# GpSimd's tree of adds ends one step earlier, VectorE sums pairs of units, and ScalarE takes over some copies

## The chip, the cores and the metric

One core of a Trainium2 chip. The metric is device microseconds (us) for one execution of the whole program; the lower, the better. Engines: TensorE (PE), VectorE (DVE), ScalarE (ACT), GpSimd (POOL) and SyncE (SP, which issues the DMAs).

## What is computed

Graph attention over 8 batches of 1024 nodes, 512 features, 16 heads of 32, with a dense adjacency matrix as bias. Cut to what matters:

```
h = relu(layernorm(x))
q, k, v = h @ Wq.T, h @ Wk.T, h @ Wv.T          (split into 16 heads)
a = q @ k.T * 512**-0.5 + 2 * adj               (per head, 1024 x 1024)
row_nonzero = any(a != 0, axis=-1)
a = where(row_nonzero, a, -inf)
p = softmax(a); p = where(isnan(p), 0, p)
y = x + (p @ v) @ Wo.T
```

The row_nonzero test is why every row of scores is also summed: GpSimd adds up the row in a tree, VectorE ends the sum, and a row whose maximum and sum are both zero is zeroed.

## The kernel before, in words

The unit of work is one head of one tile of 128 rows: scores of 128 x 1024. A batch has 128 units: 4 groups of heads (G), 8 tiles of rows (NT), 4 heads (HPG). Each engine runs a list written out by hand over slots u, one for each unit; in every slot an engine works on units at fixed distances from u. The body of a loop over batches 0 to 6 holds slots 24 to 151, ahead of it are slots 0 to 23, behind it the rest of the last batch. Engines meet at semaphores only, and each runs its list strictly in order.

What happens to unit w (S, bias, exp, T and copy are the names used below):

- **S(w)**, `scores`, L533: two matmuls of 512 columns into PSUM banks 0 and 1 or 2 and 3, by the parity of w. It waits for the bias pass of w-2, which reads the same banks.
- **bias(w)**, `bias_and_max`, L763, VectorE: one pass adds the adjacency rows and takes the row maximum, into `neg_a`, which has two buffers. It waits for S(w), for exp(w-2) and for GpSimd's first add of w-2.
- **exp(w)**, `probs`, L657, ScalarE, into `prob` (two buffers; waits for T(w-2)).
- **the tree**, GpSimd: `halve_first` L479 adds 1024 values to 512, `halve_second` L484 makes 256, `halve_last` L492 makes 128, the leaf. `sum_leaves` (L780, VectorE) then sums the leaves of four units at a time.
- **T(w)**, `turn_probs`, L543: eight transposes, four into bank 4 and four into bank 5. The first four wait for the copy of bank 4 of unit w-1, the second four for the copy of bank 5.
- **copy(w)**: ScalarE copies bank 4 (`copy_turned`, L666), VectorE bank 5 (L773), into `probT`.

Eight units make a pair of tiles (PAIR = 8). In a slot u that is a multiple of 8, TensorE runs the **burst** `times_v` (L558): 64 matmuls, probabilities times v for the eight units before, which reads `probT`. Behind it come `reciprocals` (L786 to L793, VectorE), `turn_rec` (L567), `copy_rec` (L694), `normalise` (L844), `heads_hi` (L707, ScalarE) and `heads_lo` (L848, VectorE), at fixed slots.

Order in a slot on TensorE: S(u+2), T(u), then in a burst slot S(u+3) and the burst, then `turn_rec`, then a part of a side piece. In the slot behind a burst slot no S is issued. **Side pieces** fill TensorE: projections to q and k (four matmuls of 512 columns in each of three slots, then a slot without), to v, the output projection, and, in slots 68 to 82, the transposes of the layer norm ("ln"). A finished piece is evacuated at the start of the next slot: ScalarE first (L678, L682), then VectorE (L826, L829).

Order in a slot on VectorE: the evacuation of a side piece, bias(u+2), `heads_lo` or `normalise`, in a burst slot bias(u+3), `sum_leaves`, `reciprocals`, copy(u). On ScalarE: the evacuation, exp(u+1), in a burst slot exp(u+2) as well (and in the slot behind it none), `copy_rec`, copy(u), `heads_hi`.

## Time and profile before

| | us |
|---|---|
| median of 3 runs (lowest, highest) | 3162.64 (3158.86, 3162.88) |
| the profiled execution's own time | 3164.39 |
| its span | 3162.6 |
| TensorE's mean granted clock | 0.973 |

The profile is of one execution; its page gives busy time by engine, a chain of waits that leads back from the last instruction, and the groups of instructions by line. The trace behind it answers for a stretch, a line or an engine. The rows that the prediction uses are in a section below; the times in them are from the start of the span.

### The profile page before, as it was taken

What the parts mean: (1) busy time and instruction counts of PE and PEld (TensorE: products, weight loads), DVE (VectorE), ACT (ScalarE), POOL (GpSimd) and SP (SyncE); (2) the same over time, 40 slices, a digit from 0 to 9 for tenths busy, and PEclk for the clock granted to TensorE, in tenths of its full rate; (3) what the DMA queues carried; (4) which work ended last, traced back from release to release, by engine and by line L of the source; (5) the groups of instructions that cost most, each with busy time, mean ns of one, the idle gap of its engine ahead of it and who ended that gap; (6) DMA issues with size and microseconds to landing.
All of it is one profiled execution on the core that took longest, in us unless ns stands there. A gap on an engine that the chain in (4) does not pass through costs nothing.

```text
span 3162.6 us, 77046 instructions
## 1 busy us (share of the span) xinstructions
PE 2812.3 (89%) x22848; PEld 2163.0 (68%) x22848; DVE 2503.6 (79%) x4512; ACT 2046.1 (65%) x3665; POOL 2473.2 (78%) x3190
## 2 busy tenths in 40 slices
PE   4799898989989899898998989989899898999887
PEld 3676676766767677676776757767677676777655
DVE  3588887888778888788887888878888788888895
ACT  2466665667656766567665776656766567666673
POOL 0688787878878888788887888878888788888894
PEclk7899999999999999999999999999999999999999
DMA  7486466664666556565566656666465655666433
GB/s 243 140 218 174 135 180 193 173 177 140 171 185 180 171 152 179 170 191 161 143 196 175 174 161 175 179 170 181 139 191 177 182 170 141 184 189 169 128 99 125
DMA packets 290747, 536.22 MB, mean 170 GB/s; under 512 B 21984, under 2 KB 130528, under 8 KB 288224
## 3 DMA queue, kind: packets, MB, share of 16 engines
q1 hardware_dynamic: 290272, 530.67, 58.9%
q8 instruction: 203, 3.33, 0.5%
q14 instruction: 272, 2.23, 0.3%
HBM read 406.85 MB, written 123.73 MB: 168 GB/s over the span
## 4 chain that ended last, share of the span: by engine, by line
PE 63%; issue 12%; DVE 10%; DMA 6%; ACT 4%; POOL 2%; SPq 1%; DVEq 1%; ACTq 0%; POOLq 0%
PE ps L543 19%; PE ps L558 14%; PE ps L533 10%; PE ps L584 9%; PE ps L605 5%; PE ps L593 5%; DVE probT L773 4%; DMA x_ln<-in_x 4%; DVE neg_a L763 2%; ACT prob L657 2%; POOL tree L479 1%; DMA adj_sb<-in_adj 1%; DVE neg_sum L780 1%; ACT probT L666 1%; DVE o_hl L848 1%
## 5 line engine op out<-in xcount | busy, mean ns | idle before, releaser
L479 POOL TENSOR_TENSOR tree<-neg_a 128x512 f32<-128x512 f32 x1024 | 1336.9, 1306 | 609.0 <-DVE neg_max L763 560.5
L763 DVE CUSTOM_DVE_ANT_0 neg_a<-ps,adj_sb 128x1024 f32<-128x1024 f32 x1024 | 1246.1, 1218 | 278.6 <-PE ps L533 221.0
L657 ACT ACTIVATE prob<-neg_a,neg_max 128x1024 f32<-128x1024 f32 x1024 | 1179.5, 1152 | 386.5 <-DVE neg_max L763 308.2
L543 PE MATMUL ps<-ident,prob 128*128 128x128 f32 x8192 | 1166.7, 279 | 210.0 <-DVE probT L773 113.4
L543 PEld LDWEIGHTS ps<-ident,prob 128*128 128x128 f32 x8192 | 943.4, 142 | 491.8 <-DVE probT L773 199.3
L773 DVE COPY probT<-ps 128x512 f32<-128x512 f32 x1024 | 699.9, 683 | 198.7 <-PE ps L558 193.9
L666 ACT COPY probT<-ps 128x512 f32<-128x512 f32 x1024 | 597.4, 583 | 376.8 <-PE ps L543 308.0
L484 POOL TENSOR_TENSOR tree<-tree 128x256 f32<-128x256 f32 x1024 | 757.6, 740 | 0.1
L533 PE MATMUL ps<-k_stack,q_stack 128*128 128x512 f32 x2048 | 685.2, 416 | 63.6 <-issue 46.0
L492 POOL TENSOR_TENSOR leaf<-tree 128x128 f32<-128x128 f32 x1024 | 475.9, 465 | 0.1
L558 PE MATMUL ps<-probT,v_sb 128*32 128x256 f32 x8192 | 472.8, 383 | 0.0
L533 PEld LDWEIGHTS ps<-k_stack,q_stack 128*128 128x128 f32 x2048 | 350.5, 193 | 108.9 <-issue 48.6
L558 PEld LDWEIGHTS ps<-probT,v_sb 128*32 128x32 f32 x8192 | 254.3, 110 | 204.9 <-issue 52.3
L584 PE MATMUL ps<-hT_hi,w_proj 128*128 128x512 f32 x1024 | 364.7, 417 | 6.1 <-DVE kf L826 2.9
L605 PE MATMUL ps<-w_out,o_in 128*128 128x512 f32 x768 | 228.1, 421 | 12.6 <-DMA o_in<-o_split 10.1
L584 PEld LDWEIGHTS ps<-hT_hi,w_proj 128*128 128x128 f32 x1024 | 184.5, 190 | 57.1 <-issue 25.1
L584 PE MATMUL ps<-hT_lo,w_proj 128*128 128x512 f32 x512 | 212.7, 416 | 0.0
L593 PE MATMUL ps<-w_v,hT_hi 128*128 128x256 f32 x1024 | 210.3, 293 | 0.0
L657 ACT ACTIVATION_READ_ACCUMULATOR prob<-neg_a,neg_max 128x1 f32 x1024 | 193.3, 189 | 0.0
L780 DVE TENSOR_REDUCE neg_sum<-leaf 128x4 f32<-128x512 f32 x256 | 174.2, 681 | 0.3 <-POOL leaf L492 0.3
L593 PEld LDWEIGHTS ps<-w_v,hT_hi 128*128 128x128 f32 x1024 | 162.6, 190 | 6.5 <-issue 6.2
L605 PEld LDWEIGHTS ps<-w_out,o_in 128*128 128x128 f32 x768 | 133.5, 193 | 46.1 <-issue 20.4
(50 smaller groups left out, 1511.3 us busy)
## 6 DMA issues: line engine op xcount, KB each, us to landing
adj_sb<-in_adj SPq DMA_DIRECT2D x256, 512.0 KB, 3.8
q_stack<-q_split SPq DMA_DIRECT2D x256, 256.0 KB, 6.5
k_stack<-k_split SPq DMA_DIRECT2D x128, 512.0 KB, 10.4
x_ln<-in_x SPq DMA_DIRECT2D x128, 256.0 KB, 4.1
w_proj<-w_split SPq DMA_DIRECT2D x64, 512.0 KB, 5.1
k_split<-kf SPq DMA_DIRECT2D x64, 512.0 KB, 3.5
q_split<-qf SPq DMA_DIRECT2D x64, 512.0 KB, 3.5
o_split<-o_hl SPq DMA_DIRECT2D x128, 256.0 KB, 5.4
```

The costliest lines, as they stand in the source:

```text
L479: pool.tensor_tensor(tree[:, u % 2, :], neg_a[:, u % 2, 0:512], neg_a[:, u % 2, 512:1024], ALU.add).then_inc(s_tree1, 1)
L484: pool.tensor_tensor(tree[:, u % 2, 0:256], tree[:, u % 2, 0:256], tree[:, u % 2, 256:512], ALU.add).then_inc(s_tree2, 1)
L533: mm = pe.matmul(ps[:, 2 * (u % 2) + half, :], q_stack[:, h, t * P:(t + 1) * P], k_stack[:, g % 2, h, half * HALF:(half + 1) * HALF], star ...
L543: mm = pe.transpose(ps[:, 4 + half, c * P:(c + 1) * P], prob[:, u % 2, (4 * half + c) * P:(4 * half + c + 1) * P], ident[:])
L558: mm = pe.matmul(ps[h * HD:(h + 1) * HD, 6, 0:2 * P], v_sb[:, g // 2 % VH, c, (g % 2) * P + h * HD:(g % 2) * P + (h + 1) * HD], probT[:, h ...
L584: mm = pe.matmul(side_bank, w_proj[:, which, pw, c, :], hT[ph][:, c, i * HALF:(i + 1) * HALF], start=(k == 0), stop=(k == len(steps) - 1))
L593: mm = pe.matmul(side_bank[:, j * VW:(j + 1) * VW], hT[ph][:, c, rows], w_v[:, pw, c, :], start=(k % len(steps) == 0), stop=(k % len(steps ...
L605: mm = pe.matmul(side_bank, o_in[:, i % 2, po, c, :], w_out[:, pw, c, :], start=(k == 0), stop=(k == len(steps) - 1))
L657: act.activation(prob[:, u % 2, :], neg_a[:, u % 2, :], ACT.Exp, bias=neg_max[:, n % 2, u % PAIR:u % PAIR + 1], scale=-1.0, accum_out=row_ ...
L666: act.copy(probT[:, h, 0:4, (t % 2) * P:(t % 2 + 1) * P], ps[:, 4, :].rearrange("p (c n) -> p c n", n=P)).then_inc(s_copy[0], 1)
L763: dve.tensor_tensor_reduce(neg_a[:, u % 2, :], ps[:, 2 * (u % 2):2 * (u % 2) + 2, :].rearrange("p h m -> p (h m)"), adj_sb[:, tile % 2, :] ...
L773: dve.tensor_copy(probT[:, h, 4:8, (t % 2) * P:(t % 2 + 1) * P], ps[:, 5, :].rearrange("p (c n) -> p c n", n=P)).then_inc(s_copy[1], 1)
```

## The change

- `halve_last` is gone. `halve_second` writes its 256 values straight into `leaf`, which now has 4 buffers of 256 values in place of 8 of 128. GpSimd waits for `s_leafsum` at every even unit from 4 on.
- `sum_leaves` runs at every even slot, for units u-2 and u-1 (four times for each eight units, over two leaves of 256; before twice, over four leaves of 128). It stands behind the bias passes of the slot and `heads_lo`/`normalise`, ahead of `reciprocals` and copy(u).
- `reciprocals` moves from the slot behind the burst slot into the burst slot.
- In slots with u % 8 = 1 or 5, ScalarE copies bank 5 too, behind bank 4; VectorE has no copy there.
- The waits for the burst (`s_pv1`, `s_pv`) stand only ahead of the first copy of each eight.
- In the slot behind a burst slot, S(u+3) and bias(u+3) are issued first, and none in the slot after that. The exps keep their slots.

```diff
--- before.py
+++ after.py
@@ -39,8 +39,8 @@
 U = G * UPG
 PAIR = 2 * HPG
 NP = U // PAIR
-LEAF = 128
-LEAVES = PAIR // 2
+LEAF = 256
+PAIRS = PAIR // 2
 EPS = 1e-5
 NEWTON = 3
 RSQRT_BITS = float(0x5F3759DF)
@@ -86,6 +86,7 @@
 END = [p for p in SIDE if p[1] == "out" or (p[2] < VH if p[1] == "v" else p[2] < G)]
 assert all(a[0][-1] < b[0][0] for a, b in zip(SIDE, SIDE[1:]))
 LEAD = 2
+BOTH_BY_SCALAR = (1, 5)
 SPLIT = ("k", "q", "ln")
 ROWS4 = P // HD
 STATS, STATS_STEP = 31, 4
@@ -140,8 +141,10 @@
 
     if beside_product(u):
         ahead = [u + LEAD], [u + LEAD + 1]
+    elif beside_product(u - 1):
+        ahead = [u + LEAD + 1], []
     else:
-        ahead = [] if beside_product(u - 1) else [u + LEAD], []
+        ahead = [] if beside_product(u - 2) else [u + LEAD], []
     return [units_of(pieces, units) for units in ahead]
 
 
@@ -200,7 +203,7 @@
         o_hl = sb("o_hl", [P, 2, 2 * P], F32R)
         o_in = sb("o_in", [P, 2, 2, G, P], F32R)
         tree = sb("tree", [P, 2, 512])
-        leaf = sb("leaf", [P, PAIR, LEAF])
+        leaf = sb("leaf", [P, 4, LEAF])
         neg_max = sb("neg_max", [P, 2, PAIR])
         neg_sum = sb("neg_sum", [P, PAIR])
         nonzero = sb("nonzero", [P, PAIR])
@@ -234,7 +237,7 @@
         s_qst = [sem("q_stacked_0"), sem("q_stacked_1")]
         s_qk, s_max, s_exp = sem("scores_ready"), sem("max_ready"), sem("probs_ready")
         s_tree1, s_leaf = sem("scores_read_by_gpsimd"), sem("leaf_ready")
-        s_tree2, s_leafsum = sem("tree_second_step"), sem("leaves_summed")
+        s_leafsum = sem("leaves_summed")
         s_turn = sem("probs_turned")
         s_copy = [sem("first_half_copied"), sem("second_half_copied")]
         s_rec, s_rstep = sem("rec_ready"), sem("rec_step")
@@ -481,15 +484,9 @@
 
             def halve_second(b, u):
                 pool.wait_ge(s_tree1, b * U + u + 1)
-                pool.tensor_tensor(tree[:, u % 2, 0:256], tree[:, u % 2, 0:256], tree[:, u % 2, 256:512],
-                                   ALU.add).then_inc(s_tree2, 1)
-
-            def halve_last(b, u):
-                pool.wait_ge(s_tree2, b * U + u + 1)
-                if u >= PAIR and u % LEAVES == 0:
-                    pool.wait_ge(s_leafsum, (b * U + u) // LEAVES - 1 if isinstance(b, int) else
-                                 b * (U // LEAVES) + (u // LEAVES - 1))
-                pool.tensor_tensor(leaf[:, u % PAIR, :], tree[:, u % 2, 0:128], tree[:, u % 2, 128:256],
+                if u >= 4 and u % 2 == 0:
+                    pool.wait_ge(s_leafsum, b * (U // 2) + u // 2 - 1)
+                pool.tensor_tensor(leaf[:, u % 4, :], tree[:, u % 2, 0:256], tree[:, u % 2, 256:512],
                                    ALU.add).then_inc(s_leaf, 1)
 
             pool.memset(ident[:], 0.0).then_inc(s_zero, 1)
@@ -505,8 +502,6 @@
                     for w in units_of(pieces, [u]):
                         halve_first(b, w)
                     for w in units_of(pieces, [u - 1] if u else []):
-                        halve_last(b, w)
-                    for w in units_of(pieces, [u]):
                         halve_second(b, w)
                     if u in range(STATS_END - 1, STATS_END + NEWTON) and pieces is SIDE:
                         rstd_step(b + 1, u - STATS_END + 1)
@@ -658,13 +653,13 @@
                                bias=neg_max[:, n % 2, u % PAIR:u % PAIR + 1], scale=-1.0,
                                accum_out=row_sum[:, n % 2, u % PAIR:u % PAIR + 1]).then_inc(s_exp, 1)
 
-            def copy_turned(b, u):
+            def copy_turned(b, u, half):
                 _, t, h = unit(u)
-                act.wait_ge(s_turn, (b * U + u) * 2 + 1)
-                if u >= PAIR:
+                act.wait_ge(s_turn, (b * U + u) * 2 + half + 1)
+                if u >= PAIR and u % PAIR == 0:
                     act.wait_ge(s_pv1, b * NP + u // PAIR)
-                act.copy(probT[:, h, 0:4, (t % 2) * P:(t % 2 + 1) * P],
-                         ps[:, 4, :].rearrange("p (c n) -> p c n", n=P)).then_inc(s_copy[0], 1)
+                act.copy(probT[:, h, 4 * half:4 * half + 4, (t % 2) * P:(t % 2 + 1) * P],
+                         ps[:, 4 + half, :].rearrange("p (c n) -> p c n", n=P)).then_inc(s_copy[half], 1)
 
             def evacuate(b, pieces, n, m, kind, g, i):
 
@@ -730,7 +725,9 @@
                     for n in product_at(3, u, pieces):
                         copy_rec(b, n)
                     for w in units_of(pieces, [u]):
-                        copy_turned(b, w)
+                        copy_turned(b, w, 0)
+                        if w % PAIR in BOTH_BY_SCALAR:
+                            copy_turned(b, w, 1)
                     for n in product_at(5, u, pieces):
                         heads_hi(b, n)
                     for _, _, _, kind, g, i in parts_at(pieces, u + 1):
@@ -768,16 +765,16 @@
             def copy_turned(b, u):
                 _, t, h = unit(u)
                 dve.wait_ge(s_turn, (b * U + u) * 2 + 2)
-                if u >= PAIR:
+                if u >= PAIR and u % PAIR == 0:
                     dve.wait_ge(s_pv, b * NP + u // PAIR)
                 dve.tensor_copy(probT[:, h, 4:8, (t % 2) * P:(t % 2 + 1) * P],
                                 ps[:, 5, :].rearrange("p (c n) -> p c n", n=P)).then_inc(s_copy[1], 1)
 
-            def sum_leaves(b, n, half):
-
-                units = slice(half * LEAVES, (half + 1) * LEAVES)
-                dve.wait_ge(s_leaf, b * U + PAIR * n + (half + 1) * LEAVES)
-                dve.tensor_reduce(neg_sum[:, units], leaf[:, units, :], AX.X, ALU.add).then_inc(s_leafsum, 1)
+            def sum_leaves(b, u):
+
+                n, s = divmod(u, PAIR)
+                dve.wait_ge(s_leaf, b * U + u + 2)
+                dve.tensor_reduce(neg_sum[:, s:s + 2], leaf[:, u % 4:u % 4 + 2, :], AX.X, ALU.add).then_inc(s_leafsum, 1)
 
             def reciprocals(b, n):
 
@@ -785,7 +782,7 @@
                 dve.wait_ge(s_exp, b * U + PAIR * (n + 1))
                 dve.reciprocal(rec_sum[:], row_sum[:, n % 2]).then_inc(s_rstep, 1)
                 dve.tensor_scalar(nonzero[:], neg_max[:, n % 2], 0.0, None, ALU.not_equal).then_inc(s_rstep, 1)
-                dve.wait_ge(s_leafsum, (b * NP + n + 1) * 2)
+                dve.wait_ge(s_leafsum, (b * NP + n + 1) * PAIRS)
                 dve.wait_ge(s_rstep, steps + 2)
                 dve.scalar_tensor_tensor(nonzero[:], neg_sum[:], 0.0, nonzero[:], ALU.not_equal, ALU.max
                                          ).then_inc(s_rstep, 1)
@@ -875,13 +872,11 @@
                         normalise(b, n)
                     for w in further:
                         bias_and_max(b, w)
+                    for w in units_of(pieces, [u - 2] if u >= 2 and u % 2 == 0 else []):
+                        sum_leaves(b, w)
                     for n in product_at(0, u, pieces):
-                        sum_leaves(b, n, 1)
-                    for n in product_at(1, u, pieces):
                         reciprocals(b, n)
-                    for n in product_at(-3, u, pieces):
-                        sum_leaves(b, n, 0)
-                    for w in units_of(pieces, [u]):
+                    for w in units_of(pieces, [u] if u % PAIR not in BOTH_BY_SCALAR else []):
                         copy_turned(b, w)
                     if pieces is SIDE:
                         if u in range(STATS, STATS_END, STATS_STEP):
```

The program lists show what this does to two places. First **VectorE's list in slots 92 and 93**, from bias(94) on (lines of the changed kernel are 3 lower; `ISA neg_a` is the bias pass and the row `neg_max` behind it belongs to it, the bare `ISA` and `REGISTER_ALU` rows are semaphore and register instructions). Before:

```order
L763 ISA neg_a,neg_max<-ps,adj_sb 128x1024
L763 ISA neg_max 128x1
L844 TENSOR_TENSOR o_norm<-ps,o_norm 128x256
L770 ISA
L773 COPY probT<-ps 128x4x128
L756 REGISTER_ALU
L763 ISA neg_a,neg_max<-ps,adj_sb 128x1024
L763 ISA neg_max 128x1
L780 TENSOR_REDUCE neg_sum<-leaf 128x4
L770 ISA
L773 COPY probT<-ps 128x4x128
```

and changed, to the end of slot 94:

```order
L760 ISA neg_a,neg_max<-ps,adj_sb 128x1024
L760 ISA neg_max 128x1
L841 TENSOR_TENSOR o_norm<-ps,o_norm 128x256
L777 TENSOR_REDUCE neg_sum<-leaf 128x2
L767 ISA
L770 COPY probT<-ps 128x4x128
...
L845 TENSOR_TENSOR o_hl<-o_norm,o_hl 128x256
L777 TENSOR_REDUCE neg_sum<-leaf 128x2
L767 ISA
L770 COPY probT<-ps 128x4x128
```

The sum and the copy of slot 93 have left; one sum now stands ahead of copy(92), and another between `heads_lo` (L845) and copy(94).

Second **TensorE's list from the burst of slot 88 on** (L584 and L579 are side work). Before:

```order
L533 MATMUL ps<-k_stack,q_stack 128x512 x2
L558 MATMUL ps<-probT,v_sb 32x256 x32
L574 REGISTER_ALU
L584 MATMUL ps<-hT_hi,w_proj 128x512
L584 MATMUL ps<-hT_lo,w_proj 128x512
L584 MATMUL ps<-hT_hi,w_proj 128x512 x2
L543 MATMUL ps<-ident,prob 128x128 x8
L584 MATMUL ps<-hT_lo,w_proj 128x512
L584 MATMUL ps<-hT_hi,w_proj 128x512 x2
L584 MATMUL ps<-hT_lo,w_proj 128x512
L526 REGISTER_ALU
L533 MATMUL ps<-k_stack,q_stack 128x512 x2
```

and changed:

```order
L528 MATMUL ps<-k_stack,q_stack 128x512 x2
L553 MATMUL ps<-probT,v_sb 32x256 x32
L569 REGISTER_ALU
L579 MATMUL ps<-hT_hi,w_proj 128x512
L579 MATMUL ps<-hT_lo,w_proj 128x512
L579 MATMUL ps<-hT_hi,w_proj 128x512 x2
L521 REGISTER_ALU
L528 MATMUL ps<-k_stack,q_stack 128x512 x2
L538 MATMUL ps<-ident,prob 128x128 x8
```

S(92) now stands ahead of T(89) and one slot's side work. Nothing is added to or taken from TensorE.

## Rows read from the trace of the kernel before

**Rows 1.** The page: span, and busy time by engine with its share.
```profile
span 3162.6 us, 77046 instructions
PE 2812.3 (89%) x22848; PEld 2163.0 (68%) x22848; DVE 2503.6 (79%) x4512; ACT 2046.1 (65%) x3665; POOL 2473.2 (78%) x3190
```
**Rows 2.** The page's groups: line, tiles, shapes, count | busy, mean ns | idle before, releaser.
```profile
L492 POOL TENSOR_TENSOR leaf<-tree 128x128 f32<-128x128 f32 x1024 | 475.9, 465 | 0.1
L780 DVE TENSOR_REDUCE neg_sum<-leaf 128x4 f32<-128x512 f32 x256 | 174.2, 681 | 0.3 <-POOL leaf L492 0.3
```
**Rows 3.** The waits, whole span: who for whom, us in total, times, longest.
```profile
PE ps L543 <- DVE probT L773: 113.4, 217, 2.6
DVE neg_a L763 <- POOL tree L479: 19.8, 14, 1.9
```
**Rows 4.** VectorE's timeline behind burst 88: start, us, line, [idle before <- releaser].
```profile
1513.84 0.68 DVE L780 TENSOR_REDUCE neg_sum<-leaf 128x4 f32<-128x512 f32 x1
1516.19 0.69 DVE L773 COPY probT<-ps 128x512 f32<-128x512 f32 x1 [1.67 <-PE ps L558]
1516.80 0.19 DVE L786 RECIPROCAL rec_sum<-row_sum 128x8 f32<-128x8 f32 x1
...
1518.28 0.68 DVE L773 COPY probT<-ps 128x512 f32<-128x512 f32 x1
```
**Rows 5.** VectorE's timeline, slots 92 to 94, from bias(94) to copy(94).
```profile
1524.49 1.22 DVE L763 CUSTOM_DVE_ANT_0 neg_a<-ps,adj_sb 128x1024 f32<-128x1024 f32 x1
1525.63 0.42 DVE L844 TENSOR_TENSOR o_norm<-ps,o_norm 128x256 f32<-128x256 f32 x1
1525.96 0.68 DVE L773 COPY probT<-ps 128x512 f32<-128x512 f32 x1
1526.89 1.23 DVE L763 CUSTOM_DVE_ANT_0 neg_a<-ps,adj_sb 128x1024 f32<-128x1024 f32 x1 [0.25 <-PE ps L533]
...
1528.04 0.68 DVE L780 TENSOR_REDUCE neg_sum<-leaf 128x4 f32<-128x512 f32 x1
1528.64 0.68 DVE L773 COPY probT<-ps 128x512 f32<-128x512 f32 x1
1529.31 1.22 DVE L763 CUSTOM_DVE_ANT_0 neg_a<-ps,adj_sb 128x1024 f32<-128x1024 f32 x1
...
1530.46 1.00 DVE L848 TENSOR_TENSOR o_hl<-o_norm,o_hl 128x256 fp32r<-128x256 f32 x1
1531.38 0.68 DVE L773 COPY probT<-ps 128x512 f32<-128x512 f32 x1
```
**Rows 6.** TensorE's timeline: T(92), S(95), T(93), S(97), second half of T(95).
```profile
1524.13 1.16 PE L543 MATMUL ps<-ident,prob 128*128 128x128 f32 x8 [0.86 <-ACT probT L666]
...
1526.05 0.62 PE L533 MATMUL ps<-k_stack,q_stack 128*128 128x512 f32 x2
1526.50 1.04 PE L543 MATMUL ps<-ident,prob 128*128 128x128 f32 x8
...
1530.80 0.62 PE L533 MATMUL ps<-k_stack,q_stack 128*128 128x512 f32 x2
...
1532.11 0.66 PE L543 MATMUL ps<-ident,prob 128*128 128x128 f32 x4 [0.26 <-DVE probT L773]
```
**Rows 7.** ScalarE's timeline: copy(93) and exp(95).
```profile
1527.14 0.59 ACT L666 COPY probT<-ps 128x512 f32<-128x512 f32 x1
...
1528.24 1.15 ACT L657 ACTIVATE prob<-neg_a,neg_max 128x1024 f32<-128x1024 f32 x1 [0.21 <-DVE neg_max L763]
```
**Rows 8.** Windows, burst to burst (88 to 96; 40 to 48): us, busy by engine.
```profile
1512.40:1535.51 23.11, 21.39 (x172) 16.02 (x171) 19.52 (x36) 15.66 (x28) 19.19 (x25) 1.00 0.32 101
1371.08:1393.71 22.63, 22.63 (x211) 19.35 (x210) 19.44 (x37) 15.47 (x28) 19.35 (x26) 1.00 0.81 211
```
**Rows 9.** TensorE's timeline in the last batch, where no side work is left.
```profile
3028.04 0.66 PE L543 MATMUL ps<-ident,prob 128*128 128x128 f32 x4 [1.08 <-DVE probT L773]
```
**Rows 10.** The line of heads_lo, all of it: duration ns min/median/max.
```profile
L848 DVE TENSOR_TENSOR o_hl<-o_norm,o_hl x128: 418/584/3328, 144.1 to 3133.2; 128x256 fp32r<-128x256 f32 x128
```

## The prediction

> **What bounds the kernel now.** I read the busy shares first [rows 1]: TensorE 89%, VectorE 79%, GpSimd 78%, ScalarE 65%. No engine is full, so the shares alone don't say what a change is worth; the order of waits inside a group of eight units does. So I read one group in order of time, from the burst of slot 88 at 1512.40 to that of slot 96 at 1535.51, 23.11 us in which TensorE is busy 21.39 [rows 8]. It has two halves with different limits.
>
> Behind the burst TensorE is the limit. VectorE sat idle 1.67 us until the burst ended (1516.19), then did copy(88), the four small operations of `reciprocals` and copy(89) [rows 4], all while TensorE worked through side work without a gap. The half ends at T(92), 1524.13, where TensorE had waited 0.86 us for ScalarE's copy [rows 6]; that copy stands in ScalarE's list behind the evacuation of a piece that TensorE ends in slot 90, so its time hangs on TensorE, not on VectorE.
>
> From T(92) to the next burst VectorE is the limit. From bias(94) at 1524.49 to copy(94) it has one gap, 0.25 us ahead of bias(95) [rows 5], and TensorE's transposes wait for its copies: the second half of T(95) starts at 1532.11, just behind the end of copy(94) at 1531.38 + 0.68 = 1532.06 [rows 5, 6]. Over the whole span TensorE's transposes waited 113.4 us for this copy, 217 times [rows 3]. GpSimd is not a limit: VectorE waited for it 19.8 us in all [rows 3].
>
> **The change part by part.**
>
> GpSimd loses `halve_last`, 475.9 us of busy time [rows 2]. Of that at most the 19.8 us of VectorE's waits can come back [rows 3]. I take 0: the waits are few and their stretches, the ln slots, have others behind them.
>
> VectorE: each sum still reads 512 values, so I take 681 ns for it [rows 2]. It is not shown for two outputs of 256; a copy of 512 values takes 0.68 too [rows 5], and I hold 0.6 to 0.75 possible. There are now 512 sums for 256: 256 x 0.681 = +174 us. It loses 256 copies of bank 5: 256 x 0.68 = -174 us. The balance is nil; what counts is where they stand. ScalarE gets 256 copies at 0.59 [rows 7], +151 us on an engine that is busy 65% [rows 1].
>
> `reciprocals` moves into the burst. From 1516.80 to copy(89) at 1518.28 it takes 1.48 us, and the idle time of 1.67 us [rows 4] ahead of copy(88) takes it in. On the path it gives nothing in a group with side work, since copy(89) was not waited for there; ScalarE's new copy of the same unit comes some 0.2 us ahead of T(90)'s need by my count, so it costs nothing either. S(92) ahead of T(89) fills no gap where side work already fills it, and the exp of unit 92 keeps its place behind the evacuation. GpSimd and VectorE merely get unit 92 sooner. I cost all of this at 0 in groups with side work; the cover is the side work of slots 88 and 89.
>
> Now slots 92 to 94, step by step, with T(92) and bias(94) where they were. Bias to next takes 1.14 to 1.15, normalise 0.33, a sum 0.60, copy to next 0.67 (differences of starts in [rows 5]).
> - bias(94) 1524.49, `normalise` 1525.63, the new sum 1525.96, copy(92) 1526.55 to 1527.23; before it ended at 1526.64.
> - T(93) began at 1526.50 and its second half is due about 0.45 later, 1526.95. It now starts about 1527.28.
> - From the end of a copy that a T waits for to the end of the S behind that T: copy(93) ended 1529.32 and S(97) at 1531.42 [rows 5, 6], 2.10 us. So S(96) ends at 1527.23 + 2.10 = 1529.33. From the end of an S (1526.67) to its bias pass (1526.89) 0.22 passes [rows 5, 6], so bias(96) starts at 1529.55, against 1529.31. VectorE has been free since 1527.22 + 1.15 = 1528.37: **the copy that it lost buys 1.2 us of waiting**, not progress.
> - bias(96) 1529.55, `heads_lo` 1530.70, the second new sum 1531.62, copy(94) 1532.22 to 1532.90, against 1532.06: **+0.84 us**. From there the evacuation, bias(97), copy(95) and bias(98) follow back to back, and the burst comes 0.84 later.
> - ScalarE in slot 93: copy(93) of bank 4 started 1527.14 and takes 0.59 [rows 7]; bank 5 is turned by about 1527.95, so its copy ends near 1528.6, ahead of T(94)'s second half. exp(95) moves from 1528.24 [rows 7] to about 1529.0, two microseconds before T(95). It hides.
>
> In groups with v pieces TensorE has no idle time at all, 22.63 of 22.63 [rows 8], so any wait put into T(93) and T(95) shows; VectorE has a little more room there. I take 0.6 for these, near the length of one sum, 0.84 at most, and 0.65 over all dense groups; the bounds are 0.3 (if half a sum fits into slack that I don't see) and 0.84.
>
> Of the 128 groups, 108 have q, k, v or output work in their second half (3 ahead of the loop, 7 x 14, 7 in the last batch), 14 are ln groups, 6 in the last batch have none. Dense: 108 x 0.65 = +70 us (+32 to +91). ln: no side work in the odd slots, so S(u+2) follows T at once, VectorE doesn't idle, and one sum more against one copy less comes out even: 0 (-1.2 to +0.6 each, -17 to +8). Bare groups: T(90) waited 1.08 us for copy(89) behind `reciprocals` [rows 9], which goes, with a little more: 6 x -1.5 = -9.
>
> Sum: +70 + 0 - 9 = +61 us on the profiled execution's 3164.4, so 3225. That execution lies 1.8 us above the median, so **3224**.
>
> A rule that bears on a term: `heads_lo` took 1.00 us at 1530.46 while its median is 0.584 and its minimum 0.418 [rows 5, 10]; if GpSimd's shorter tree left it alone, up to 0.58 of a dense group's 0.84 would go. The Trainium skill says ("SBUF — State Buffer", Who interferes with whom) that a VectorE instruction with two SBUF inputs contends with a GpSimd instruction that reads SBUF, and `heads_lo` has two; by it the sum would be some 20 us lower. I don't take the relief: GpSimd's first add starts as the bias pass ends, and `heads_lo` does too, before and after the change. With the minimum in place of the median in all 128 passes it would be worth 128 x 0.166 = 21 us, and this group's own 0.58 in all 108 dense groups 63 us; both would still leave my case's sum at the time before or above it.
>
> **The rivals.**
>
> 1. *Faster, VectorE is bound all the way round (0.17).* Decides: whether S(96) is there when bias(95) ends. If VectorE enters slot 92 0.6 us or more earlier than before, because unit 92 came early and `reciprocals` is out of the way, copy(92) is not late, nothing idles, the two sums and the missing copy cancel, and the gains of the light groups stand alone: 20 groups x 1.2 = 24 us, about 3140. For it: VectorE's one gap of 0.25 us in [rows 5] shows that it is nearly the limit. Against: bias(94) follows copy(91), which follows an evacuation that waits for TensorE's piece.
> 2. *No change (0.09).* What is lost in 92 to 94 is about what the light groups give: 3164. The Trainium skill ("Perfetto Trace Analysis", Identifying the Most-Contended Engine) goes by the engine with the highest occupancy. Among the three vector-like engines that is VectorE, 2503.6 us [rows 1], whose work stays the same by my count above, so an engine-by-engine view gives no change.
> 3. *ScalarE becomes the limit (0.06).* Two copies in a row in slots 1 and 5 of each eight hold up exp and the next T by one copy each: 2 x 0.59 x 128 = 151 us on top of mine, cut by idle time to about 100: 3320. Against: the spare 0.2 and 2 us above.
> 4. *Slower, my case (0.68)*, from 3169 (3162.6 + 32 - 17 - 9) to 3253 (3162.6 + 91 + 8 - 9); sums of 0.75 in place of 0.68 add 2 x 0.07 x 108 = 15, to 3268.
>
> **The numbers.** A measurement of this kernel can tell about 0.2%, 6 us. Faster by more: rival 1, 0.17. Within: rival 2 and little else, 0.09. Slower: 0.74. The range runs from 3150 to 3272: it holds my case with its bounds, the port's relief of 63 us taken from its 3224 (3161), rival 2 and the near edge of rival 1, and leaves out most of rival 1 and rival 3.
>
> **What would show it.** In the changed kernel's profile: VectorE's busy time within 20 us of 2504, GpSimd near 1997, ScalarE near 2197. In slots 92 to 94, a wait of about 1 us ahead of bias(96), released by TensorE's scores, where there was none, and the second halves of T(93) and T(95) waiting for VectorE's copy; `neg_sum` with a larger share in the chain of waits. Burst to burst 88 to 96 near 23.9. I am wrong if bias(94) starts clearly sooner after the burst than before (rival 1), or if T(90) or T(94) waits for ScalarE's copy (rival 3).

## The result and the profile after

| | us |
|---|---|
| median of 4 runs with the change | 3207.5 |
| median of 4 runs of the kernel before, beside them | 3162.8 |
| ratio, with its 95% interval | 1.0139 (1.0122 to 1.0155) |
| span of the profiled execution, before and now | 3162.6, 3205.4 |

The change makes the kernel 1.4% slower. The forecast was 3224, in a range of 3150 to 3272.

The page of the changed kernel, busy time by engine, against [rows 1]:

```profile
PE 2811.0 (88%) x22848; PEld 2156.2 (67%) x22848; DVE 2544.4 (79%) x4512; ACT 2153.8 (67%) x3921; POOL 2083.9 (65%) x2166
```

GpSimd lost 389 us of busy time (the third add's row had 476; the rows of neighbouring adds overlap a little, and the busy time counts that once) and the kernel got slower: the busy time of an engine does not say what it holds up. VectorE, whose work should have stayed equal, has 41 us more. By the rows of its lines, `rec_rep` has 109 us more (169.4 for 59.9), `heads_lo` 30 less (65.1 for 95.2), and the operation ahead of `rec_rep` that writes `nonzero` from the sums 28 less (27.7 for 55.8). These are operations that run beside GpSimd's adds. The trace by tile shows the two larger ones (duration ns min/median/max), `rec_rep` of the kernel before,

```profile
L793 DVE TENSOR_TENSOR rec_rep<-nonzero,rec_sum x128: 424/425/929, 131.4 to 3128.8; 128x256 f32<-128x256 f32 x128
```

and both of the changed one:

```profile
L790 DVE TENSOR_TENSOR rec_rep<-nonzero,rec_sum x128: 424/1439/1450, 127.5 to 3167.4; 128x256 f32<-128x256 f32 x128
L845 DVE TENSOR_TENSOR o_hl<-o_norm,o_hl x128: 419/421/1112, 143.3 to 3176.8; 128x256 fp32r<-128x256 f32 x128
```

`rec_rep`, now in the burst, takes 1439 ns at the median in place of 425; `heads_lo` 421 in place of 584 [rows 10].

The two timelines of slots 92 to 95 answer to [rows 5] and [rows 6]. VectorE, with start, us, line and the wait ahead:

```profile
1545.39 0.68 DVE L777 TENSOR_REDUCE neg_sum<-leaf 128x2 f32<-128x512 f32 x1
1545.98 0.68 DVE L770 COPY probT<-ps 128x512 f32<-128x512 f32 x1
1546.58 1.22 DVE L760 CUSTOM_DVE_ANT_0 neg_a<-ps,adj_sb 128x1024 f32<-128x1024 f32 x1
...
1549.15 1.23 DVE L760 CUSTOM_DVE_ANT_0 neg_a<-ps,adj_sb 128x1024 f32<-128x1024 f32 x1 [1.35 <-PE ps L528]
...
1550.30 0.42 DVE L845 TENSOR_TENSOR o_hl<-o_norm,o_hl 128x256 fp32r<-128x256 f32 x1
1550.64 0.68 DVE L777 TENSOR_REDUCE neg_sum<-leaf 128x2 f32<-128x512 f32 x1
1551.23 0.68 DVE L770 COPY probT<-ps 128x512 f32<-128x512 f32 x1
```

TensorE (T(92), the second half of T(93), S(96), the second half of T(95), the start of the burst of slot 96):

```profile
1543.55 1.16 PE L538 MATMUL ps<-ident,prob 128*128 128x128 f32 x8 [0.86 <-ACT probT L661]
...
1546.72 0.66 PE L538 MATMUL ps<-ident,prob 128*128 128x128 f32 x4 [0.20 <-DVE probT L770]
...
1548.13 0.62 PE L528 MATMUL ps<-k_stack,q_stack 128*128 128x512 f32 x2
...
1551.97 0.66 PE L538 MATMUL ps<-ident,prob 128*128 128x128 f32 x4 [0.52 <-DVE probT L770]
...
1555.36 0.85 PE L553 MATMUL ps<-probT,v_sb 128*32 128x256 f32 x12
```

The reader is to see the loop: the sum at 1545.39 puts copy(92) at 1545.98; T(93)'s second half waits for it, at 1546.72; so S(96) ends at 1548.75 and VectorE, which has no copy to make in slot 93, waits 1.35 us for it; then the second sum, at 1550.64, puts copy(94) later, and T(95) waits for that. The engine that had been back to back here now has a hole, and what it had to do behind the hole grew.

A group can be cut in two by starts in TensorE's timeline: from the burst to the T four units on, and from there to the next burst. For the 15 groups of one batch (the one with the loop's end left out), in us:

```
slot of the burst        24    32    40    48    56    64    72    80    88    96   104   112   120   128   136
first part, before     12.56 11.80 11.80 11.80 11.74 12.29 14.37 11.04 11.73 11.73 11.72 11.82 11.65 11.93 11.66
first part, changed    12.77 11.80 11.79 11.74 11.73 12.21 13.90 11.10 11.72 11.73 11.81 11.84 11.65 11.62 11.62
second part, before    11.37 11.35 10.83 10.99 12.62 11.34 11.12 11.38 11.38 11.33 10.83 11.51 11.40 10.98 11.10
second part, changed   11.80 12.42 11.80 11.88 12.62 11.83 11.25 11.82 11.81 11.80 11.82 11.93 11.10 11.93 11.75
```

The first part is the same to 0.1 us in 12 of 15. The second part goes to 11.8 or so in most groups, whatever it was. What tells the groups apart is not the kind of side work but how long `heads_lo` took before. Where it took 0.93 to 1.01 us (slots 24, 80, 88, 96 and 112) the second part grows by 0.42 to 0.47; where it took 0.42 to 0.59 (slots 32, 40, 48, 104, 128 and 136) it grows by 0.65 to 1.07. Slots 56 (0) and 120 (-0.30) follow neither, and nothing here says why. The sum of the 13 dense groups is +7.4 us, 0.57 each; over all 15 groups and both parts it is +7.4 too, since the ln groups' +0.6 (slots 64 and 72) and the first parts' -0.6 cancel.

The same cut over the whole profiled execution adds up to its +42.8 us: +57 in the second parts of 107 dense groups, -10 in their first parts (half of it in the groups at slot 144, which the table leaves out), 0 in the ln groups, -2 in the six groups without side work, and -2 ahead of the first burst and behind the last. In two dense groups the kernel before alone lost 2.7 and 3.9 us that the same groups of its other batches don't; without these the +57 would be +64.

One view misleads. The chain that ended last, by line, in the changed kernel:

```profile
POOL leaf L489 11%; PE ps L538 9%; POOL tree L482 7%; PE ps L553 7%; PE ps L528 5%; PE ps L579 4%; PE ps L600 4%; DVE probT L770 4%; DVE neg_sum L777 2%; DVE neg_a L760 2%; ACT prob L652 1%; PE ps L588 1%; DMA x_ln<-in_x 1%; DVE o_hl L845 1%; DMA adj_sb<-in_adj 0%
```

It gives GpSimd's two lines 18%, while GpSimd sat idle ahead of its first adds for 1041.7 us by the page. The chain went down GpSimd's list, and another 33% of the span is marked "issue", where the engine waited for nothing that the profile shows (12% in the kernel before). The first two experiments leave GpSimd's list as it is and get the loss back.

### The profile page after: what moved, and what is told of

Its sections match the earlier page's. It is cut to its first block, busy times and chain, and to the rows that moved or that the text cites. A ratio compares the mean times of both kernels' runs of the same rounds, so it can differ in the third digit from the quotient of the medians.

```text
span 3205.4 us, 74756 instructions
## 1 busy us (share of the span) xinstructions
PE 2811.0 (88%) x22848; PEld 2156.2 (67%) x22848; DVE 2544.4 (79%) x4512; ACT 2153.8 (67%) x3921; POOL 2083.9 (65%) x2166
## 4 chain that ended last, share of the span: by engine, by line
issue 33%; PE 31%; POOL 19%; DVE 10%; DMA 2%; ACT 2%; POOLq 1%; DVEq 1%; SPq 0%; ACTq 0%
POOL leaf L489 11%; PE ps L538 9%; POOL tree L482 7%; PE ps L553 7%; PE ps L528 5%; PE ps L579 4%; PE ps L600 4%; DVE probT L770 4%; DVE neg_sum L777 2%; DVE neg_a L760 2%; ACT prob L652 1%; PE ps L588 1%; DMA x_ln<-in_x 1%; DVE o_hl L845 1%; DMA adj_sb<-in_adj 0%
## 5 line engine op out<-in xcount | busy, mean ns | idle before, releaser
L482 POOL TENSOR_TENSOR tree<-neg_a 128x512 f32<-128x512 f32 x1024 | 1327.1, 1296 | 1041.7 <-DVE neg_max L760 958.1
L661 ACT COPY probT<-ps 128x512 f32<-128x512 f32 x1280 | 733.8, 585 | 425.3 <-PE ps L538 356.7
L489 POOL TENSOR_TENSOR leaf<-tree 128x256 f32<-128x256 f32 x1024 | 779.3, 761 | 0.0
L770 DVE COPY probT<-ps 128x512 f32<-128x512 f32 x768 | 524.1, 682 | 63.2 <-PE ps L538 62.2
L579 PE MATMUL ps<-hT_hi,w_proj 128*128 128x512 f32 x1024 | 364.3, 417 | 5.9 <-DVE kf L823 2.9
L777 DVE TENSOR_REDUCE neg_sum<-leaf 128x2 f32<-128x512 f32 x512 | 347.3, 678 | 0.0
L600 PE MATMUL ps<-w_out,o_in 128*128 128x512 f32 x768 | 228.5, 422 | 10.9 <-DMA o_in<-o_split 8.5
L579 PEld LDWEIGHTS ps<-hT_hi,w_proj 128*128 128x128 f32 x1024 | 184.3, 190 | 55.3 <-issue 25.1
L579 PE MATMUL ps<-hT_lo,w_proj 128*128 128x512 f32 x512 | 212.7, 415 | 0.0
L790 DVE TENSOR_TENSOR rec_rep<-nonzero,rec_sum 128x256 f32<-128x256 f32 x128 | 169.4, 1324 | 4.4
```

What stands on the lines that cost most here:

```text
L482: pool.tensor_tensor(tree[:, u % 2, :], neg_a[:, u % 2, 0:512], neg_a[:, u % 2, 512:1024], ALU.add).then_inc(s_tree1, 1)
L489: pool.tensor_tensor(leaf[:, u % 4, :], tree[:, u % 2, 0:256], tree[:, u % 2, 256:512], ALU.add).then_inc(s_leaf, 1)
L579: mm = pe.matmul(side_bank, w_proj[:, which, pw, c, :], hT[ph][:, c, i * HALF:(i + 1) * HALF], start=(k == 0), stop=(k == len(steps) - 1))
L600: mm = pe.matmul(side_bank, o_in[:, i % 2, po, c, :], w_out[:, pw, c, :], start=(k == 0), stop=(k == len(steps) - 1))
L661: act.copy(probT[:, h, 4 * half:4 * half + 4, (t % 2) * P:(t % 2 + 1) * P], ps[:, 4 + half, :].rearrange("p (c n) -> p c n", n=P)).then_in ...
L770: dve.tensor_copy(probT[:, h, 4:8, (t % 2) * P:(t % 2 + 1) * P], ps[:, 5, :].rearrange("p (c n) -> p c n", n=P)).then_inc(s_copy[1], 1)
```

## The experiments

Ratios are to the kernel before, run beside them on the same chip, with 95% intervals; to compare with the change, set them against its 1.0139. Theory A is the prediction's: the places of the two sums, ahead of copy(92) and ahead of copy(94).

**e1: both sums of slots 4 and 6 in slot 5.** In the changed kernel:

```diff
-                    for w in units_of(pieces, [u - 2] if u >= 2 and u % 2 == 0 else []):
+                    for w in units_of(pieces, {0: [u - 2], 2: [u - 2], 5: [u - 3, u - 1]}.get(u % PAIR, []) if u >= 2 else []):
                         sum_leaves(b, w)
```

> The changed kernel, with the two sums of slots 4 and 6 of each eight moved into slot 5, behind the bias pass and into the 1.35 us in which VectorE waits there for the scores of unit 96. Theory A (the sums ahead of copy(92) and copy(94) hold up T(93) and T(95)): T(93) and T(95) stop waiting for VectorE's copy in dense groups, the half from T(92) to the next burst falls from 11.8 to about 11.0 us, the time is 3130 to 3165. Rival B (ScalarE's two copies in a row cost the time): both waits stay, no less than 3195. Rival C (the reciprocals in the burst, with rec_rep at 1.32 us, cost it): no less than 3195.

Measured: 3120.5, ratio 0.9849 (0.9832 to 0.9867), below even what theory A expected. Same operations, same GpSimd, 2.9% less than the change and 1.5% less than before. VectorE and TensorE in slots 92 to 95, from copy(92) and T(93) on:

```profile
1508.70 0.68 DVE L770 COPY probT<-ps 128x512 f32<-128x512 f32 x1
1509.64 1.22 DVE L760 CUSTOM_DVE_ANT_0 neg_a<-ps,adj_sb 128x1024 f32<-128x1024 f32 x1 [0.26 <-PE ps L528]
...
1510.79 1.27 DVE L777 TENSOR_REDUCE neg_sum<-leaf 128x2 f32<-128x512 f32 x2
1512.07 1.22 DVE L760 CUSTOM_DVE_ANT_0 neg_a<-ps,adj_sb 128x1024 f32<-128x1024 f32 x1
```

```profile
1509.25 1.03 PE L538 MATMUL ps<-ident,prob 128*128 128x128 f32 x8
...
1511.51 1.03 PE L538 MATMUL ps<-ident,prob 128*128 128x128 f32 x8
...
1513.78 1.17 PE L538 MATMUL ps<-ident,prob 128*128 128x128 f32 x8
```

Both sums, 1.27 us, stand where VectorE waited 1.35, bias(96) follows at once, and T(93), T(94) and T(95) run unbroken. The second parts are 10.7 to 10.9 in 8 of the 13 dense groups. Theory A holds; rivals B (ScalarE's copies) and C (the longer `rec_rep`), which wanted 3195 or more, fall.

**e2: the sums of slots 2, 4 and 6 behind copy(u).**

```diff
-                    for w in units_of(pieces, [u - 2] if u >= 2 and u % 2 == 0 else []):
+                    for w in units_of(pieces, [u - 2] if u >= 2 and u % PAIR == 0 else []):
                         sum_leaves(b, w)
...
                         copy_turned(b, w)
+                    for w in units_of(pieces, [u - 2] if u % PAIR in (2, 4, 6) else []):
+                        sum_leaves(b, w)
```

> The changed kernel, with the sums of slots 2, 4 and 6 behind copy(u) in place of ahead of it. Theory A: T(93) and T(95) are released as early as before; the sum behind copy(94) still holds up the evacuation and copy(95) by 0.6 us, against which heads_lo gives back up to 0.58: 3150 to 3185. Rivals B and C: no change from the 3207 of the change, since VectorE's work and ScalarE's list are the same.

Measured: 3147.6, ratio 0.9929 (0.9911 to 0.9947). A little under the range: more than the whole loss comes back with nothing changed but the order of a sum and a copy in three slots of eight of VectorE's list.

**e9 and e10: one sum each.** In the table that e1 puts in, `{0: [u - 2], 2: [u - 2], 5: [u - 3], 6: [u - 2]}` for e9 and `{0: [u - 2], 2: [u - 2], 4: [u - 2], 5: [u - 1]}` for e10.

> The changed kernel with the sum of slot 4 alone moved into slot 5 (that of slot 6 stays ahead of copy(94)). By theory A as first counted, the sum of slot 4 only makes the scores of unit 96 late by some 0.4 us, and that of slot 6 costs its own 0.6: this kernel gets back a third to a half of the way from 3207 to 3120, 3165 to 3185. If the two sums cost the same or the first costs nothing, 3150 or 3200.

> The changed kernel with the sum of slot 6 alone moved into slot 5. Theory A: copy(94) comes 0.6 us sooner, 3140 to 3165; T(93) still waits for copy(92).

Measured: e9 3169.2, 1.0013 (0.9999 to 1.0026); e10 3162.2, 0.9998 (0.9988 to 1.0009). Both lie in their ranges. Moving the sum of slot 4 gives back 1.26%, that of slot 6 1.41%, both 2.90%. Neither half is the cause alone, and they add up within the intervals. The second part of group 88 reads 11.42 and 11.28, against 11.81 and 10.87 with none and both moved.

**e3: VectorE copies in slot 5 again.**

```diff
-BOTH_BY_SCALAR = (1, 5)
+BOTH_BY_SCALAR = (1,)
```

> The changed kernel, but in slot 5 of each eight VectorE copies bank 5 again (ScalarE does so in slot 1 only). Theory A: the copy falls into the 1.35 us that VectorE waits ahead of bias(96), which shrinks to about 0.7, and the time stays at 3200 to 3215. Rival B: T(94) and exp(95) come sooner and the time falls by half the loss or more, to 3185 or less.

Measured: 3222.3, ratio 1.0174 (1.0154 to 1.0194). Against the change +0.35%, and just above the expected range, a small miss; rival B's way would have been down. The second part of group 88 is 11.81, as in the change: 0.68 us of copying put on VectorE costs nothing there. It costs in other groups (slot 40: 12.12 for 11.80; slot 56: 13.22 for 12.62).

**e4: the tree's part alone, on the kernel before.** In the changed kernel:

```diff
-BOTH_BY_SCALAR = (1, 5)
+BOTH_BY_SCALAR = ()
...
-    elif beside_product(u - 1):
-        ahead = [u + LEAD + 1], []
     else:
-        ahead = [] if beside_product(u - 2) else [u + LEAD], []
+        ahead = [] if beside_product(u - 1) else [u + LEAD], []
...
-                    for n in product_at(0, u, pieces):
+                    for n in product_at(1, u, pieces):
                         reciprocals(b, n)
```

> The kernel before with the tree's part alone (leaves of 256, a sum at each even slot ahead of the copy); all copies, the scores and the reciprocals as before. Theory A: the full loss comes from here, VectorE has one sum more in each second half and the copy of slot 5 falls into the wait: 3200 to 3230. Rivals B and C: near 3165, since neither ScalarE's copies nor the reciprocals have moved.

Measured: 3233.0, ratio 1.0205 (1.0187 to 1.0222), 3 us above the expected range. The tree's part alone costs more than the whole change.

**e6: ScalarE's part alone, on the kernel before.** ScalarE's `copy_turned` takes the half as an argument, as in the change, and VectorE leaves out slots 1 and 5.

```diff
+                        if w % PAIR in BOTH_BY_SCALAR:
+                            copy_turned(b, w, 1)
...
-                    for w in units_of(pieces, [u]):
+                    for w in units_of(pieces, [u] if u % PAIR not in BOTH_BY_SCALAR else []):
```

> The kernel before with ScalarE's part alone (it copies bank 5 too in slots 1 and 5, VectorE has 256 copies fewer; sums of four units as before). Theory A: VectorE waits for the scores of unit 96 in place of copying, and little comes back: -0.1 to -0.3 us in each dense group, 3125 to 3160. Rival B (ScalarE's pairs of copies cost): 3175 or more.

Measured: 3138.9, ratio 0.9904 (0.9880 to 0.9927). A gain of 1.0%, in the expected range: this part is good, and ScalarE is not a limit. It doesn't come the way that was expected, a little in each dense group: in the batch of the table the second part of group 88 stays at 11.38, and the gain stands at slots 56 (12.03 for 12.62) and 120 (10.51 for 11.40) and in the first part of the group at slot 144 (-1.0).

**e5: the scores' part alone, on the kernel before** (only these lines):

```diff
+    elif beside_product(u - 1):
+        ahead = [u + LEAD + 1], []
     else:
-        ahead = [] if beside_product(u - 1) else [u + LEAD], []
+        ahead = [] if beside_product(u - 2) else [u + LEAD], []
```

> The kernel before with the scores' part alone (S and bias of unit 92 right behind the burst slot). Theory A: nothing in groups with side work, 1 us or less in each of the 20 light groups: 3140 to 3165. A rival that the early scores are a cost or the source of a gain of their own in dense groups would show as more than 0.5% either way.

Measured: 3497.1, ratio 1.1043 (1.1017 to 1.1069). A miss, and the largest number of the study. VectorE behind a burst:

```profile
1666.31 1.22 DVE L765 CUSTOM_DVE_ANT_0 neg_a<-ps,adj_sb 128x1024 f32<-128x1024 f32 x1 [0.99 <-PE ps L535]
...
1667.46 0.20 DVE L788 RECIPROCAL rec_sum<-row_sum 128x8 f32<-128x8 f32 x1
...
1667.73 1.19 DVE L792 SCALAR_TENSOR_TENSOR nonzero<-neg_sum,nonzero 128x8 f32<-128x8 f32 x1
1668.95 0.64 DVE L795 TENSOR_TENSOR rec_rep<-nonzero,rec_sum 128x256 f32<-128x256 f32 x1
1669.51 0.68 DVE L775 COPY probT<-ps 128x512 f32<-128x512 f32 x1
```

and TensorE:

```profile
1670.24 0.93 PE L545 MATMUL ps<-ident,prob 128*128 128x128 f32 x4 [1.92 <-DVE probT L775]
1670.96 0.63 PE L569 MATMUL ps<-ident,rec_rep 128*128 128x128 f32 x2
```

The bias pass of the early unit waits 0.99 us for its scores, and the reciprocals and copy(89), which used to run in that time, are queued behind it. T(90) waits 1.92 us. A part of this wait is GpSimd's: its first add of the early unit runs from 1667.62 for 1.27 us, and the small operation at 1667.73 takes 1.19 beside it, where its median in the changed kernel is 0.17. The first part of a group is 13.9 to 16.0 us in place of 11.0 to 12.6 (slot 72 aside); the second is as before (11.36 for 11.38 in group 88).

**e7: the changed kernel with the reciprocals back in slot 1** (`product_at(1, u, pieces)` in place of 0).

> The changed kernel with the reciprocals back in the slot behind the burst. Theory A: 3200 to 3215, as the change, and rec_rep back from 1324 ns towards 470. Rival C (rec_rep's longer time in the burst holds up copy(88)): 3190 or less.

Measured: 3386.3, ratio 1.0687 (1.0662 to 1.0711). A miss of the same kind: with copy(89) on ScalarE, what is late is the turn of the reciprocals.

```profile
1625.83 0.44 PE L562 MATMUL ps<-ident,rec_rep 128*128 128x128 f32 x2 [1.16 <-DVE rec_rep L790]
```

The first part of group 88 is 13.11 for 11.72. `rec_rep` came down only to a median of 905 ns, and the time rose by 5.4% where rival C wanted 3190 or less. That this operation's 1.4 us in the burst cost nothing is shown by e11 below rather than by this run.

**e12: early scores and reciprocals in the burst, on the kernel before**, a test of the reason just given.

> The kernel before with the early scores and the reciprocals in the burst slot, no other part. The scores alone gave 3497; the theory formed on that run is that the reciprocals and copy(89) then stood behind bias(92), which waits for TensorE. With the reciprocals back ahead of it only copy(89) is late: T(90) waits about 1 us less, and the turn of the reciprocals no longer waits at all: 3180 to 3300. If the early scores themselves are the harm (TensorE or the score banks), it stays above 3450.

Measured: 3186.3, ratio 1.0079 (1.0055 to 1.0103). In the expected range. Of the 10.4%, 9.6 are gone by moving the four small operations one slot ahead. The early scores can only be had with that. What is left stands mainly in the first parts of the groups at slots 64 (+1.7 us) and 80 (+0.6).

**e11: e1 with the scores and the reciprocals where they were before the change.**

> The kernel with both sums in slot 5 (3120), but the scores of unit 92 and the reciprocals where they were before the change. If the early scores are worth nothing under side work and up to 1 us in the 20 light groups: 3120 to 3145. If they carry the gain of that kernel: 3155 or more.

Measured: 3118.4, just under the first range, ratio 0.9858 (0.9832 to 0.9883), against 0.9849 (0.9832 to 0.9867) for e1. No difference can be told: the early scores with the reciprocals' move are together worth nothing, as the prediction had it, `rec_rep`'s longer time in the burst included. This version and e1 beat both kernels.

**e8: the kernel before without GpSimd's third add.**

```diff
                 pool.tensor_tensor(tree[:, u % 2, 0:256], tree[:, u % 2, 0:256], tree[:, u % 2, 256:512],
-                                   ALU.add).then_inc(s_tree2, 1)
+                                   ALU.add).then_inc(s_leaf, 1)
...
+            pool.memset(leaf[:], 0.0)
...
-                    for w in units_of(pieces, [u - 1] if u else []):
-                        halve_last(b, w)
```

> The kernel before without GpSimd's third add; the sums read leaves that stay zero, so the sum of a row is left out of the test for rows of zeros. It asks where heads_lo's time comes from. If GpSimd's second add stands in its way (it has the two inputs in one memory side that GpSimd reads too), heads_lo falls from a median of 584 ns to near 420 and the half from T(92) to the burst of slot 96 falls by 0.3 to 0.5 us: 3120 to 3150. If it doesn't, heads_lo keeps its 584 ns, and the time is 3155 to 3165.

Measured: 3130.9, ratio 0.9881 (0.9858 to 0.9904). `heads_lo`:

```profile
L839 DVE TENSOR_TENSOR o_hl<-o_norm,o_hl x128: 417/420/1344, 144.9 to 3101.3; 128x256 fp32r<-128x256 f32 x128
```

In the expected range. The median of `heads_lo` fell from 584 to 420 ns with nothing of VectorE's list touched, and the second part of group 88 from 11.38 to 11.10. In this batch the second part falls by 0.3 to 0.6 us in the five groups in which `heads_lo` had taken 0.93 to 1.01 us, and by less than 0.1 in the others of the table. In the last batch, where `reciprocals` stands on the path [rows 9], the first parts of the groups at slots 72 to 112 fall by 1.1 to 1.4 us each; the operation that writes `nonzero` takes 1.12 us in one such group of the kernel before, and 0.19 on the mean in e8. A shorter tree on GpSimd is worth 1.2% by itself in this place. In the kernel before, GpSimd's second add ran just when `heads_lo` started (1530.46):

```profile
1530.44 0.74 POOL L484 TENSOR_TENSOR tree<-tree 128x256 f32<-128x256 f32 x1
```

## Why the prediction came out as it did

**The direction and the mechanism held, the size of several terms did not.** The bounds (TensorE behind the burst, VectorE from T(92) on), the 1.2 us of waiting ahead of bias(96) (1.35), copy(92) and copy(94) as the places, the waits of T(93) and T(95), the first part of group 88 unchanged: each is in the rows after, and e1, e2, e9 and e10 show that the sums' places are the cause. T(92) came 11.72 us behind the burst, before 11.73.

**The worked group, 88, was mis-sized.** The steps said +0.84; it shows +0.43. The step that failed is the one that kept `heads_lo` at 0.92 from its start to the next operation, because "GpSimd's first add starts as the bias pass ends, and `heads_lo` does too, before and after the change". Before the change GpSimd ran its second add at that moment, a backlog of three adds for each unit: the row of 1530.44 stands 0.02 us ahead of `heads_lo`. The changed GpSimd had caught up and waited for the bias pass, and its first add started 0.16 us behind `heads_lo` (1550.30):

```profile
1550.46 1.39 POOL L482 TENSOR_TENSOR tree<-neg_a 128x512 f32<-128x512 f32 x1 [0.59 <-DVE neg_max L760]
```

Now the add was the longer one, 1.39 us against the 1.28 or 1.29 of the rows around it, and `heads_lo` took 0.42, start to next 0.34, so 0.58 came back. So the prediction's sentence is true of the changed kernel and false of the one before. The Trainium skill's rule ("SBUF — State Buffer", Who interferes with whom), that a VectorE instruction with two SBUF inputs contends with a GpSimd instruction that reads SBUF, was the one to follow here: the trace agrees, 421 ns for 584 in the change and 420 in e8, and the prediction set it aside for a wrong reason. Against that 0.58, 0.17 was lost that the sum did not have: from the end of S(96) to bias(96) it took 0.40 us, not the 0.22 measured at unit 95. Unit 96 is the first of a tile and has one wait more, but that is not why: unit 92 is the first of a tile too, waits for its scores as well (bias(92) at 1537.31), and took 0.23. The cause stays open.

**The dense groups with v work were mis-sized the other way.** It took 0.6 for them, 0.84 at most; groups 40 and 104 show +0.97 and +0.99. `heads_lo` took 0.44 and 0.55 there before, so little or no relief came, and TensorE, which had no idle time, had nothing to take up a wait with. The prediction took a sum's length where its own steps, worked through for such a group, give more: 0.84 and the 0.17 make 1.01. The kind of side work was not what decides: slot 32, with a q piece, shows +1.07, and slot 96, with v pieces and a `heads_lo` of 0.93 before, +0.47. The two errors have opposite signs, and that 0.65 on the mean met 0.57 is luck in part.

**The light groups and the first parts.** The ln groups came out at +0.49 and +0.13 in their second parts, for 0; the first parts fell by 0.08 and 0.47, and over all of them it is 0, as predicted. The six groups without side work were put at -9 us, 1.5 each, and gave 2. The first parts of the dense groups were put at nothing and gave 10. So the +61 of the sum met +43 on the profiled execution: 57 for 70 in the second parts of the dense groups, 10 that the sum didn't have, and 7 too much for the bare ones, with 2 at the two ends.

**GpSimd's shorter tree at 0** missed in its reason. The sum looked only at VectorE's waits for GpSimd, 19.8 us, and these rose to 36.1 in the changed kernel. What a shorter tree is worth, 1.2% in e8, comes back in VectorE operations that run beside GpSimd's adds. That also upset one of the signs given, VectorE's busy time within 20 us of 2504: it is 2544, by `rec_rep`, which the prediction moved into the burst at its old length. Copy(88) starts 4.09 us behind the burst's start for 3.79 before, and T(89) didn't wait for it. GpSimd's 2084 and ScalarE's 2154, for 1997 and 2197, differ from sums of rows because rows overlap.

**The reciprocals and early scores at 0** held for the change as it is (e11 against e1). But the reason given, that copy(89) was not waited for, was too weak, since it didn't see that the reciprocals' move was a condition, not an extra. A wait was added ahead of them in VectorE's list by the early bias pass, and e5 and e7 show what that costs when they stay behind it: 10.4% against the kernel before, and 5.4% against the change. For the change the question had no effect, since both moved; for the expectations of e5 and e7 it was the miss.

**Parts and whole.** Tree +2.05%, ScalarE's copies -0.96%, scores with reciprocals +0.79%: +1.88, for +1.39 measured. The scores' cost on the kernel before would be copy(89) behind the bias pass, which ScalarE takes over in the whole; that is argued, and no run isolates it. GpSimd's relief is inside the tree's +2.05: with e8's 1.2% taken out of it, an estimate, the sums alone would cost some 3.2%.

**The rivals.** VectorE bound all the way round (0.17) did not happen: VectorE entered slot 92 when it did before. ScalarE as a limit fell by e3 and e6. Rival 2, no change, did not happen either. It was told with the Trainium skill's reading by the engine with the highest occupancy ("Perfetto Trace Analysis", Identifying the Most-Contended Engine); VectorE's share is 79% before and after, and the time moved by 1.4%. e1 and the change have the same operations, with shares of 82% and 79%; what differs by 2.9% is the order.

## What to carry to other kernels

When an engine's list is strictly in order, cost an operation by who waits for what stands behind it, not by its length: two sums of 0.68 us in each eight slots, moved by one slot, were worth 2.9%. Taking work off an engine that is nearly full only helps if what it does next is ready by then; if not, put there the work that stands in somebody's way (e1). And before a wait is put into a list, read down the list for everything that used to run in that time: e5 lost 10% by a bias pass issued "earlier".

## What the runs showed of the hardware

**VectorE and GpSimd slow each other's operations by where they meet.** `rec_rep` has a median of 425 ns when it runs behind the burst, 1439 ns beside GpSimd's first add in the burst. In the changed kernel VectorE's starts at 1534.56, GpSimd's add runs from 1534.44:

```profile
1534.56 1.44 DVE L790 TENSOR_TENSOR rec_rep<-nonzero,rec_sum 128x256 f32<-128x256 f32 x1
```

```profile
1534.44 1.28 POOL L482 TENSOR_TENSOR tree<-neg_a 128x512 f32<-128x512 f32 x1
```

It ends about 1.0 us later than alone, 0.3 behind the add's end at 1535.72; so it looks held until the add is over, not slowed in proportion. `heads_lo` of the kernel before does the same: started 0.02 us behind the add of 1530.44, it ends at 1531.46, 0.3 behind that add's end. So does an operation on 8 values in e5, which takes 1.19 us beside an add that started 0.11 us ahead of it, and ends 0.03 behind the add. Where VectorE's operation starts first, as `heads_lo` at 1550.30 in the changed kernel, it keeps its 0.42 and GpSimd's add is the longer one. The sums, with one input, have 671/680/684 ns (min/median/max) in 512 of them, wherever they stand.

**A wait of 1.9 us on TensorE cost clock too.** In e5, windows around T(90)'s wait (us, busy by engine, then the granted clock, the DMA share and GB/s):

```profile
1660.80:1670.20 9.40, 7.52 (x87) 5.10 (x86) 6.40 (x13) 4.14 (x7) 8.08 (x11) 1.00 0.25 83
1670.20:1674.00 3.80, 3.76 (x13) 3.08 (x14) 0.72 (x2) 0.66 (x2) 0.00 (x0) 0.55 0.00 0
1674.00:1678.00 4.00, 3.49 (x24) 2.79 (x23) 4.00 (x8) 3.88 (x8) 2.12 (x3) 1.00 0.34 131
```

The granted clock is 1.00 up to the end of the wait of 1.92 us, 0.55 in the 3.8 us behind it, most of them at the 1.2 GHz level, and 1.00 again after. Side matmuls of 512 columns took 0.63 us there in place of 0.40. Over the whole of e5 the mean clock is 0.943, against 0.973 before. In the changed kernel, whose waits on TensorE in group 88 are 0.2 to 0.9 us, it is 0.975: none of its loss is clock.
